# Bias by single-row products, squares shared between two engines, other orders, and the context loaded in slices

## The edit

- The bias of the last feed-forward goes into PSUM ahead of the product: the reciprocal of the token's factor is turned into a row (a transpose, copied by ScalarE), and a product of one row deep multiplies it with the bias row, so that the gelu, with the factor as its scale, reads PSUM. VectorE's eight additions go; eight float32 products, two transposes, two copies and two reciprocals come.
- Of the eight squares of h, VectorE takes two of the second half.
- The context's transpose arrives in four transfers, each ahead of its part of the first weights, and is split in four steps; 12 warm-up products stand behind the first group of context products instead of 30 ahead of it.
- The orders of all engines change in many places, with other places for the filler products, and some pieces of weights use other raw buffers. The first output addition stands between the two last quantisations.

```diff
@@ -442,22 +449,26 @@
                 sp.wait_ge(PV_done, first_p[UNITS])
             sp.dma_start(raw[raw_at(n)][:], io["weights"][n]).then_inc(w_arrived[raw_at(n)], 16)
 
-        def load_parts(name):
+        def load_context(k):
+            sp.dma_start(ctT[:, k, :], ctxT_in[:, k, :]).then_inc(ctT_arrived[k], 16)
+
+        def load_parts(name, chosen=range(4)):
             n, parts = position(name), EARLY[name]
             to, before = raw_at(n), before_in_raw(n)
             if before is not None:
                 sp.wait_ge(w_first, before + 1)
                 await_second(sp, ORDER[before])
-            for j in range(parts):
+            for j in [j for j in chosen if j < parts]:
                 cols = slice(j * PIECE // parts, (j + 1) * PIECE // parts)
                 arrived = w_arrived[to] if j == parts - 1 else part_arrived[name, j]
                 sp.dma_start(raw[to][:, cols], io["weights"][n, :, cols]).then_inc(arrived, 16)
 
-        sp.dma_start(ctT[:], ctxT_in).then_inc(ctT_arrived, 16)
-        load_parts("kc")
+        for k in range(DC):
+            load_context(k)
+            load_parts("kc", (k,))
         sp.dma_start(x_even[:], x_in).then_inc(x_arrived, 16)
+        sp.dma_start(ident[:], io["c_ident"]).then_inc(ident_arrived, 16)
...
@@ -756,7 +766,7 @@
 
         def warm_up():
             pe.wait_ge(warm_set, 1)
-            for _ in range(30):
+            for _ in range(12):
                 pe.matmul(Q[:], junk[:, 0, :], junk[:].rearrange("p h d -> p (h d)"), start=True, stop=True)
 
         def keep_started():
@@ -769,66 +779,66 @@
             pe.wait_ge(kt_done, 2 * TT)
             pe.wait_ge(casts, 2)
 
+        context_keys(0)
         warm_up()
-        context_keys(0)
         context_keys(1)
         context_keys(2)
         context_keys(3)
         tokens(0)
         context_values(0)
+        context_values(1)
         tokens(1)
-        context_values(1)
         context_values(2)
+        context_values(3)
         turn_keys(0)
...
             if prior: turn_probs(u - 1, 2)
+            if ahead: project(u + 2, 1)
             if prior: values(u - 1, 0)
-            if ahead: project(u + 2, 1)
+            if prior: values(u - 1, 1)
             if prior and blocks[u - 1] > 3: turn_probs(u - 1, 3)
             if u == 0: keep_started()
-            if prior: values(u - 1, 1)
             if prior: values(u - 1, 2)
             if u >= 2: sum_heads(u - 2, 1)
+            if u == 0: keep_started()
             if prior and blocks[u - 1] > 3: values(u - 1, 3)
+            if u == 0: keep_started()
         u = UNITS - 1
         turn_probs(u, 0)
         sum_heads(u - 1, 0)
...
@@ -938,18 +948,31 @@
                 last = pe.transpose(bf(XT[t])[:, k * P:(k + 1) * P], xq[:, k * P:(k + 1) * P], ident_bf[:])
             last.then_inc(XT_full, 1)
 
+        def turn_factors(t):
+
+            pe.wait_ge(per_done, t + 1)
+            if t == 1:
+                pe.wait_ge(exp1_done, 2 * 2 * E1)
+            pe.transpose(RQ[t], per_from_q[:, t:t + 1].to_broadcast([P, P]), ident[:]).then_inc(RQ_full, 1)
+
+        def add_bias(t, blocks_of_h):
+
+            pe.wait_ge(row_done, t + 1)
+            pe.wait_ge(late_arrived, 2 * 16)
+            if t == 0:
+                pe.wait_ge(*((gelu_done, 2) if blocks_of_h[0] == 2 else (xqt_done, 1)))
+            if t == 1:
+                pe.wait_ge(gelu_done, NS)
+            for n in blocks_of_h:
+                pe.matmul(H[t][n][:], row_from_q[t][32 * n:32 * n + 1, :], b1[32 * n:32 * n + 1, n * 512:(n + 1) * 512],
+                          start=True, stop=False)
+
         def first_product(t, n):
             if n == 0:
                 pe.wait_ge(xqt_done, t + 1)
                 pe.wait_ge(w_first, len(ORDER))
-            if t == 1 and n < 3:
-                pe.wait_ge(exp1_done, 2 * 2 * E1)
-            if t == 0 and n >= 2:
-                pe.wait_ge(hb_done, n - 1)
-            if t == 1 and n == 3:
-                pe.wait_ge(hb_done, NS)
             for k in range(DC):
-                last = pe.matmul(H[t][n][:], xqt[:, k, :], w1t[:, k, n * 512:(n + 1) * 512], start=k == 0, stop=k == DC - 1)
+                last = pe.matmul(H[t][n][:], xqt[:, k, :], w1t[:, k, n * 512:(n + 1) * 512], start=False, stop=k == DC - 1)
             last.then_inc(H_full, 1)
 
         def keep_warm():
...
-        turn_probs1(10)
+        values1(4)
         turn_probs1(11)
-        values1(4)
         scores1(7)
         turn_probs1(12)
         turn_probs1(13)
+        keep_clock(1, B[3])
         values1(5)
         turn_probs1(14)
-        turn_xq(0)
         turn_probs1(15)
         values1(6)
+        turn_xq(0)
+        turn_factors(0)
         values1(7)
+        add_bias(0, (0, 1))
         first_product(0, 0)
         turn_outputs(1)
         first_product(0, 1)
+        add_bias(0, (2, 3))
         first_product(0, 2)
-        keep_clock(11, PT1[0])
+        keep_clock(0, PT1[0])
         first_product(0, 3)
+        turn_factors(1)
         turn_xq(1)
+        add_bias(1, (0, 1, 2, 3))
         first_product(1, 0)
         first_product(1, 1)
         first_product(1, 2)
         first_product(1, 3)
-        keep_clock(12, PT1[0])
-        keep_clock(4, Y1[1])
+        keep_clock(4, PT1[0])
+        keep_clock(5, Y1[1])
         turn_hq(0, 0)
         turn_hq(0, 1)
-        keep_clock(6, Y1[1])
+        keep_clock(1, Y1[1])
         second_product(0, 0)
         second_product(0, 1)
         turn_hq(1, 0)
...
@@ -1262,10 +1295,10 @@
             exps(u, 1)
             if prior: keep_probs(u - 1, 0)
             if prior: keep_probs(u - 1, 1)
-            exps(u, 2)
             if u + 1 < UNITS: keep_queries(u + 1)
             if prior: keep_probs(u - 1, 2)
             if prior and blocks[u - 1] > 3: keep_probs(u - 1, 3)
+            exps(u, 2)
             exps(u, 3)
             if u + 2 < UNITS: square(u + 2)
             if prior: keep_output(u - 1)
@@ -1336,15 +1369,19 @@
             after(act, H_full, NS * t)
             act.activation(xqt[:].rearrange("p k q -> p (k q)"), XT[t][:].bitcast(BF16)[:, 0:D], ACT.Copy).then_inc(xqt_done, 1)
 
+        def keep_factors(t):
+            act.wait_ge(RQ_full, t + 1)
+            act.activation(row_from_q[t][:], RQ[t], ACT.Copy).then_inc(row_done, 1)
+
         def gelu(t, n):
-            own = hf[t][:, n * 512:(n + 1) * 512]
-            act.wait_ge(hb_done, NS * t + n + 1)
-            act.activation(own, own, ACT.Gelu).then_inc(gelu_done, 1)
+            act.wait_ge(per_done, t + 1)
+            act.wait_ge(H_full, NS * t + n + 1)
+            act.activation(hf[t][:, n * 512:(n + 1) * 512], H[t][n][:], ACT.Gelu, scale=from_q[0][:, t:t + 1]).then_inc(gelu_done, 1)
 
         def square_h(t, n):
             act.wait_ge(gelu_done, NS * t + n + 1)
             act.wait_ge(fx_sq, TT)
-            after(act, h_sq, NS * t + n)
+            after(act, h_sq, SQUARED.index((t, n)))
             act.activation(junk1[:], hf[t][:, n * 512:(n + 1) * 512], ACT.Square,
                            accum_out=sq1[1][:, t, n:n + 1]).then_inc(h_sq, 1)
 
...
         keep_sum()
         exps1(11)
         keep_probs1(9)
+        exps1(12)
         keep_probs1(10)
-        exps1(12)
         exps1(13)
         keep_probs1(11)
         square_x(0)
-        exps1(14)
         keep_probs1(12)
         keep_probs1(13)
+        exps1(14)
         exps1(15)
         keep_probs1(14)
+        keep_probs1(15)
+        keep_factors(0)
         keep_xq(0)
-        keep_probs1(15)
         keep_outputs1(1)
         gelu(0, 0)
+        gelu(0, 1)
         square_x(1)
-        gelu(0, 1)
         square_h(0, 0)
+        square_h(0, 1)
         gelu(0, 2)
+        square_h(0, 2)
+        keep_factors(1)
+        gelu(0, 3)
...
+        def invert(t):
+            dve.reciprocal(per_from_q[:, t:t + 1], from_q[0][:, t:t + 1]).then_inc(per_done, 1)
 
         def largest(t, n):
             dve.wait_ge(gelu_done, NS * t + n + 1)
             own.done(dve.tensor_reduce(am[:, t, n:n + 1], hf[t][:, n * 512:(n + 1) * 512], AX_X, ALU.max,
                                        apply_absolute_value=True))
 
+        def square_half(t, n):
+            dve.wait_ge(gelu_done, NS * t + n + 1)
+            own.settle()
+            part = hf[t][:, n * 512:(n + 1) * 512]
+            own.done(dve.scalar_tensor_tensor(out=squares[:], in0=part, scalar=1.0, in1=part, op0=ALU.mult, op1=ALU.mult,
+                                              accum_out=sq1[1][:, t, n:n + 1]))
+
         def measure_h(t):
             own.settle()
             own.done(dve.tensor_reduce(am1[1][:, t:t + 1], am[:, t, :], AX_X, ALU.max))
-            dve.wait_ge(h_sq, NS * (t + 1))
+            dve.wait_ge(h_sq, NS if t == 0 else len(SQUARED))
             own.done(dve.tensor_reduce(sq_sum[1][:, t:t + 1], sq1[1][:, t, :], AX_X, ALU.add))
             own.settle()
```

(212 more changed lines are left out.)

25 lines of the change are left out of this document (9 added, 16 removed).

## What the kernel has to compute

```python
x = x + jnp.tanh(g_xattn[0]) * _L0_xattn_ref(_layernorm(x), ctx_2048, ...)
x = x + jnp.tanh(g_ffn[0]) * _L0_ffn_ref(_layernorm(x), ...)
x = x + jnp.tanh(g_xattn[1]) * _L1_xattn_ref(_layernorm(x), ctx_2048, ctx_2048)
x = x + jnp.tanh(g_ffn[1]) * _L1_ffn_ref(_layernorm(x), w1, b1, w2, b2)

def _L0_xattn_ref(x, h_ctx_kv, wq, wk, wv, wo, wk_ctx, wv_ctx, q_norm_w, k_norm_w):
    ...
    k_ctx = (h_ctx_kv @ wk_ctx)
    v_ctx = (h_ctx_kv @ wv_ctx)
    ...

def _L1_ffn_ref(x, w1, b1, w2, b2):
    def bit_linear(x, w, b, dim_in):
        x_norm = x / sqrt(mean(x * x) + 1e-6) * dim_in ** (-0.5)
        scale = 127.0 / clip(max(abs(x_norm)), 1e-5)
        x_q = clip(round(x_norm * scale), -128, 127) / scale
        w_q = sign(w) * mean(abs(w))
        return einsum('bsd,od->bso', x_q, w_q) + b
    h = bit_linear(x, w1, b1, 512)
    h = gelu(h, approximate=False)
    return bit_linear(h, w2, b2, 2048)
```

## Baseline

| | |
|---|---|
| time before, median of 3 | 299.86 us (298.86 to 300.32) |
| the profiled execution, its time | 301.57 us |
| its span on the slowest core (core 6) | 299.8 us; the 8 cores 291.1 to 299.8 |
| TensorE busy | 275.9 us (92%) |
| VectorE busy | 199.3 us (66%) |
| ScalarE busy | 190.4 us (64%) |
| GpSimd busy | 145.4 us (48%) |
| granted TensorE clock, mean, core 0 / core 6 | 0.986 / 0.942 |
| TensorE busy in 60 to 100 us | 39.60 of 40 us |
| TensorE, VectorE, ScalarE busy in 270 to 280 us | 8.52, 9.31, 7.37 of 10 us |
| the same in 280 to 290 us | 9.35, 8.99, 7.57 of 10 us |

### Profiler output for the unedited kernel

The page is one execution under the profiler, slowest core; times in us unless marked ns, Lnnn a source line. Parts: engine busy times, 40 slices in busy tenths (PEclk is TensorE's granted clock), DMA queues, the critical chain, the costliest instruction groups (busy, mean ns, idle before and its releaser), DMA issues. The chain is left out here.

```text
span 299.8 us, 4224 instructions; the slowest of 8 cores (291.1 to 299.8 us)
## 1 busy us (share of the span) xinstructions
PE 275.9 (92%) x1410; PEld 204.0 (68%) x1410; DVE 199.3 (66%) x430; ACT 190.4 (64%) x410; POOL 145.4 (48%) x143
## 2 busy tenths in 40 slices
PE   8889997999999999899979999999699899978994
PEld 3467885778878878676657888788478556653451
DVE  0679976578385575835655479679385665848972
ACT  2477845677577575766452564789696665866770
POOL 0036698998778679768520719480700000412300
PEclk9999889999999999999999889988979966979999
DMA  5989751613041331422089864998842220000001
GB/s 91 277 290 268 258 159 32 196 56 111 31 140 34 109 89 52 142 73 67 2 238 315 288 173 124 265 235 228 240 141 70 86 91 1 2 0 0 3 0 70
DMA packets 8581, 37.82 MB, mean 126 GB/s; under 512 B 1136, under 2 KB 2544, under 8 KB 4976
## 3 DMA queue, kind: packets, MB, share of 16 engines
q1 hardware_dynamic: 8560, 37.56, 42.8%
HBM read 37.03 MB, written 0.52 MB: 125 GB/s over the span
## 5 line engine op out<-in xcount | busy, mean ns | idle before, releaser
L396 POOL TENSOR_TENSOR w_lo<-raw,w_hi 128x512 fp32r<-128x512 f32 x50 | 66.4, 1339 | 22.7 <-ACT w_hi L1145 22.6
L133 PE MATMUL bank<-w_hi,nt_hi 128*128 128x512 f32 x112 | 47.1, 421 | 0.4 <-DVE w_lo L396 0.4
L135 PE MATMUL bank<-w_lo,nt_hi 128*128 128x512 f32 x112 | 46.0, 410 | 0.0
L134 PE MATMUL bank<-w_hi,nt_lo 128*128 128x512 f32 x112 | 46.0, 410 | 0.0
L1145 ACT ACTIVATE w_hi<-raw 128x2048 fp32r<-128x2048 f32 x14 | 26.9, 1919 | 6.2 <-PE bank L135 5.9
L133 PEld LDWEIGHTS bank<-w_hi,nt_hi 128*128 128x128 f32 x112 | 22.6, 202 | 5.5 <-issue 0.8
L1206 ACT ACTIVATE prob<-bank,nmax 128x384 f32<-128x384 f32 (+1 forms) x32 | 20.1, 632 | 9.7 <-DVE nmax L1577 9.7
L135 PEld LDWEIGHTS bank<-w_lo,nt_hi 128*128 128x128 f32 x112 | 22.6, 202 | 4.7
L495 POOL TENSOR_TENSOR rstd<-ve,minus_half 128x1 f32<-128x1 f32 x6 | 3.6, 594 | 45.4 <-DVE ve L1488 45.4
L134 PEld LDWEIGHTS bank<-w_hi,nt_lo 128*128 128x128 f32 x112 | 22.6, 202 | 4.2
L518 POOL TENSOR_SCALAR prob<-prob,rsum 128x384 f32<-128x384 f32 (+1 forms) x32 | 20.2, 640 | 4.8 <-DVE rsum L1582 4.7
(11 more groups left out here) (224 smaller groups left out, 717.2 us busy)
## 6 DMA issues: line engine op xcount, KB each, us to landing
raw<-in_weights SPq DMA_DIRECT2D x18, 1024.0 KB, 6.1
raw<-in_weights SPq DMA_DIRECT2D x8, 512.0 KB, 11.5
raw_late<-in_weights SPq DMA_DIRECT2D x4, 1024.0 KB, 6.6
raw_b<-in_weights SPq DMA_DIRECT2D x2, 1024.0 KB, 11.2
raw<-in_weights SPq DMA_DIRECT2D x4, 256.0 KB, 9.5
raw_d<-in_weights SPq DMA_DIRECT2D x1, 1024.0 KB, 9.8
raw_a<-in_weights SPq DMA_DIRECT2D x1, 1024.0 KB, 12.4
raw_c<-in_weights SPq DMA_DIRECT2D x1, 1024.0 KB, 18.0
```

The source lines that it names most:

```text
L133: pe.matmul(out, wh, xh, start=(start and k == 0), stop=False)
L134: pe.matmul(out, wl, xh, start=False, stop=False)
L135: last = pe.matmul(out, wh, xl, start=False, stop=(stop and k == len(terms) - 1))
L396: eng.tensor_tensor(lo_of(name)[:, own, :], raw4(name)[:, own, :], hi_of(name)[:, own, :].bitcast(F32), ALU.subtract).then_inc(w_second_po ...
```

## On the chip

New time over old: 1.0352, so slower.

The changed kernel took 310.16 us (309.58 to 310.52, 4 runs) beside 299.88 us (298.86 to 300.32, 4 runs) for the kernel before: ratio 1.0352, 95% interval 1.0315 to 1.0388, slower. Three of the four times of the kernel before, and its trace, are those that stand ahead of the prediction; one, 299.89 us, stands beside the changed kernel's four. The changed kernel's profiled execution took 309.82 us, with a span of 308.0 us on core 0.

What follows compares the result with a forecast made beforehand. It took arrivals to bound the start, and a chain through both feed-forward halves the last stage. 299.86 + 2.5 (last stage) - 1 (second attention), start and first attention nothing, gave 301.4 us, range 295.5 to 305.5.

Steps and rivals of the forecast that it cites:

- the clock: Whole kernel: no term of its own; changes priced from durations in the earlier profile were added to 299.86 us.
- the start is no gain, within 1 us either way: Start: first weight pair after half the bytes, last after the same bytes, VectorE's later splits waiting; no gain, within 1 us.
- a single-row float32 product takes 0.95 us, and four of them 3.8: Last feed-forward's bias products, 512 columns: 0.95 us each, against 1.02 for 128 rows; four ahead of the 16 products, 3.8.
- the 16 products of the second half would keep 3.6 us and end near 286: Last feed-forward: the 16 products that started at 277.57, delayed by four bias products, end near 286 rather than 281.2 us.
- Its own delays, 1.5, 0.7 and 3.8 us: Last stage: two bias products about 1.5 us, turned factors and a copy some 0.7, four more bias products 3.8.
- the last stage ends 2 to 3 us later: Last feed-forward: VectorE without the additions follows the products closely, taking back most of the delay; end 2 to 3 us later.
- the second attention gives 1 us: Second attention, its chain through three engines: new orders credited with 1 us.

## Looking back

### Why the prediction was wrong

It forecast 301.4 us, 1.5 more than before, and 310.16 were measured, outside its range of 295.5 to 305.5. The main cause of the measured outcome is the granted TensorE clock of that occasion: 0.81 on every core from 207 us to the end, broken only by falls to 0.50. The very same kernel without that stretch reached its last addition to the output at 294.5 and 295.6 us on its median core, against 302.4 with it, and with the stretch it was level with them, within 0.6 us, when the second attention began at 235 us. So some 7 to 8 us of the 10.3 (6.8 and 7.9 by the two traces) are that stretch. The rest is the change's own: without the stretch it measured 303.3 against 300.7 us, 2.6 more (ratio 1.0091, 1.0041 to 1.014).

Why the stretch came where it did is open. All four executions of the changed kernel in the first measurement had mean clocks near 0.92 on most cores; in one of them two cores had 0.988 and 0.971 and took 296.3 us, beside 305.8 to 307.8 on the other six, so the same program on the same chip also ran without a stretch of that length (that execution wasn't traced). The kernel before, in its one trace of the first measurement, had 0.81 as well, but near 33 to 48 and 168 to 207 us, where it cost it 3.0 us by 235 us (233.9 against 230.9 without), regained by fewer falls to 0.50 in the second attention. Of nine traces on three later chips, of both kernels and of their mixtures, one has any: that of the changed kernel with ten filler products, on two of its eight cores, from 35 to 195 us. So the program alone doesn't set the level. That this program, where the level comes at all, draws it to its end, can't be excluded: beside the changed kernel's four executions stands one of the kernel before, 299.89 us, and it wasn't traced. The Trainium skill's page "Advanced Engine Details and Errata" (section Clock Domains) names two things that slow the array, the gate to 1.2 GHz when it is idle and a power limiter; no run here shows that the 0.81 is the second.

The failed step is the clock, a term that it put at nothing without a reason: every other term was priced by durations at a granted clock of 1.00 and the sum added to 299.86, as if the clock would stay as it was, although the table ahead of it had mean clocks of 0.942 to 0.986, and the changed kernel's mean clock was 0.916 on the core that ended last. The term measured 7 to 8 us. That the time without the stretch, 303.3 us, lies within 2 us of the forecast is partly luck, as its other errors cancel. Its terms, one by one, by the runs without the stretch:

- That the start is no gain, within 1 us either way: mis-sized. The changed kernel's keys were measured 4.4 us later (24.2 against 19.7 us), and with the old start alone put back the median core ended 2.0 us earlier. The first context products now run at 0.43 us apart instead of 0.23, and the 12 warm-up products, which the prediction saw ahead of the second group, took 3.9 us of TensorE there; on core 0 of the first measurement the four low parts of the first weights were ready by 14.6 us, and the second group started behind those products at 16.7. No run leaves these 12 products out.
- That a single-row float32 product takes 0.95 us, and four of them 3.8: the four were mis-sized. Four took 1.07 us (272.94 to 274.01), about as long as a pair (1.06, 267.81 to 268.87). They stand on rows 0, 32, 64 and 96 of the array and run at the same time. The Trainium skill says so on "TensorE: Matmul & The Clock Gate", section "Part 3: Packing small matmuls — row/col tiling": products on different bands of 32 rows run side by side. The trace agrees.
- That the 16 products of the second half would keep 3.6 us and end near 286: the duration was wrong, 5.0 to 5.3 us at a clock that fell to 0.50. Its own delays, 1.5, 0.7 and 3.8 us, add up to 287.2 and not to 286. The dropped fillers have no term in it; they held the clock on most cores. Ten filler products put into the waits took the median core's end from 294.5 to 293.1 us and the time from 303.3 to 300.6. The Trainium skill's page "TensorE: Matmul & The Clock Gate", section "HAM oscillation — how this bites in real kernels", tells of waits between groups of products that let the clock fall back to the lower level; the granted clock agrees, at 0.50 on all 8 cores behind waits of 1.49, 0.81 and 0.81 us, on 2 of 8 with the fillers.
- That the last stage ends 2 to 3 us later: the sum of a product cost too large and a clock cost left out. On the median core it took 32.5 us instead of 31.9 (from the quantised tokens to the last addition). Put alone into the kernel before it cost 5.2 us on the slowest core (306.3 against 301.1 us, three executions); why more there than in the whole change is open.
- That the second attention gives 1 us: mis-sized. From its first maximum to the quantised tokens the median core took 26.8 us instead of 31.3. The kernel before fell to 0.50 near 240 us for some 10 us on most cores, and the changed one, with other places for the fillers, mostly didn't; the gain pays for the start.

With the whole last stage of before put back, the kernel was nearly level with before (ratio 1.0023, 0.9994 to 1.0051); with only the start put back, also (1.0011, 0.9959 to 1.0062). Either may be worth most of the 2.6 us, but the intervals overlap that of the changed kernel, which was timed on another chip, and with the old last stage the median core ended no earlier (294.6 against 294.5 us). In these traces no core had the stretch at 0.81, so they can't tell what either does to it.

### What to carry to other kernels

Read the granted clock of every stretch before pricing it, and give a range the width that the clock can take: here the same program ended 7 to 8 us apart on its median core. Filler products in TensorE's waits aren't idle work to be cut; take each out with an eye on the products behind it. And measure the changed kernel itself beside every set of undoings: if three unrelated ones all "cure" it, look first whether it is ill on that occasion at all.

### What the runs showed of the hardware that was not expected

- A granted level of 0.81 beside 1.00 and 0.50, held for 4 to 160 us at a time; in one execution two cores had it from 35 to 195 us while six with the same program had 1.00 (at 0.81 a float32 product of 512 columns took 1.23 us instead of 1.02). In an untraced execution two cores took 296.3 us at mean clocks of 0.988 and 0.971 beside six at 0.916 to 0.923 that took 305.8 to 307.8.
- Two single-row float32 products of 512 columns take 1.06 us and four take 1.07, all on different 32-row bands.
- Falls to 0.50 hit cores of one execution at the same point of the program or not at all: with the same instructions core 4 took 305.5 us (clock 0.955) and core 0 295.3 us (0.988).
